# A burst of sums for every group where half embeddings of four fields are met

## The chip, the cores and the metric

The kernel runs on one core of a Trainium2 chip. The metric is the device time of one execution in microseconds (us); the time given for a version is the median of its runs. TensorE (PE in the profile, PEld for its weight loads) does the matrix products, VectorE (DVE) and ScalarE (ACT) read its results from PSUM, GpSimd (POOL) gathers table rows and adds, SyncE (SP) issues the other transfers.

## The reference, cut to what matters

The batch has 512 rows, and each row has 32 fields with an embedding of 64 numbers. Every pair of fields is met through a 64 x 64 matrix of its own, and the 496 numbers go with 16 dense ones through three layers. All of it is in float32.

```python
e = jnp.stack([tbl_0[ids[:, 0]], tbl_1[ids[:, 1]], ..., tbl_31[ids[:, 31]]], axis=1)   # 512 x 32 x 64
row, col = np.triu_indices(32, k=1)
z = jnp.einsum('bni,oni,bno->bn', e[:, row], kernel, e[:, col])                        # 512 x 496
h = jnp.concatenate([z, dense_ctx], axis=1)
h = jnp.maximum(h @ W_top1 + b_top1, 0.0)      # 512 columns
h = jnp.maximum(h @ W_top2 + b_top2, 0.0)      # 256 columns
y = h @ W_top3                                 # 1 column
```

## The kernel before, in words

Everything lies transposed: embedding numbers on the partitions, the batch of 512 along the free dimension. Two fields share a tile `e_pair[:, q]` of 128 partitions, 16 such tiles in all. The fields are renumbered so that six small tables come first (looked up with one-hot matrices, L418); the other 26 are gathered by POOL (L302) and transposed by TensorE (L407) as the main loop needs them.

The main loop (L459) passes over 128 **couples** k. For a couple, TensorE multiplies two field embeddings of tile q by weights from `k_sb` (L474): two matmuls of 64 x 128 weights, one on the upper and one on the lower 64 partitions, into the two banks of one of three slots of `t_ps`. Then VectorE multiplies the slot with the embeddings that are met (L389). TensorE may not start couple k before VectorE is done with couple k-3, whose slot it takes (L467). In the trace, a float32 matmul is two records, so a couple is four PE records at L474.

There are two main kinds of couples. In couples 0 to 71 (and 96, 97, 126, 127) a product meets two whole fields. In the others (QUAD), the tiles `e_quad` hold half embeddings of four fields, 32 partitions each, so that one product meets halves of four fields; first halves go to `prod`, second halves to `half`, and POOL adds the two (L311).

The products must still be summed over partitions. That is a matmul with a selector of 32 columns (L432) that adds into `z_ps`. Couples are gathered in **groups**: a plain group has two couples, a QUAD group four (two of first halves, then two of second halves, so after POOL's additions there are again two tiles to sum). `sum_up(g)` issues four matmuls on four strips of 32 PSUM partitions, eight records in the trace. There are 51 groups; 36 to 41 and 43 to 49 are QUAD groups.

The order of TensorE's work is written out ahead of time. `BURST_AFTER` (L112 to 122) says after which couple TensorE leaves the couples for a **burst** of sums, and of which groups. A group is ready LAG = 3 couples after its end, a QUAD group QUAD_LAG = 10 couples after. A burst is made when BURST = 2 groups are ready, or when a chunk of 32 rows is full. In the burst TensorE waits for the multiplies of a plain group, or for both additions of a QUAD group (L444). `TRANSPOSE_AFTER` places the transposes in the same way. After couple 127 comes the end stage: layer 1 over the finished chunks (L489), the last three groups (48 to 50) as one burst, the rest of layer 1, layer 2 (L517) and layer 3 (L524).

Other waits that hang on this order: VectorE waits for the sums of group g-6 before it writes group g (L378), and for the additions of the third QUAD group before when it writes second halves (L380). ScalarE copies `z_ps` out when a chunk is complete (L327). SP loads `k_sb` in pieces of eight couples, three pieces ahead (L284).

Of the kernel before, what the change touches and what calls it, by code (L numbers as in the profile page):

```python
# [51 lines left out]
GROUPS = []  # L52
# [40 lines left out]
def ends(g):  # L93

    return GROUPS[g][0] + (4 if GROUPS[g][1] else 2)
# [12 lines left out]

LAG, QUAD_LAG, BURST = 3, 10, 2
BURST_AFTER = {}  # L112
_next = 0
for _k in range(NC):
    _ready = _next
    while _ready < NG and ends(_ready) + (QUAD_LAG if GROUPS[_ready][1] else LAG) <= _k + 1:
        _ready += 1
    _ready = min([_ready] + [g for g in range(_next + 1, NG) if GROUPS[g][2] != GROUPS[_next][2]])
    if _ready - _next >= BURST or _ready > _next and GROUPS[_ready - 1][3] + (
            4 if GROUPS[_ready - 1][1] else 2) == CHUNK_ROWS:  # L120
        BURST_AFTER[_k] = range(_next, _ready)
        _next = _ready
# [479 lines left out]
```

## Time and profile before

| | |
|---|---|
| median of 3 runs | 242.89 us (242.4 to 243.16) |
| the profiled execution | 241.95 us, its span 240.1 us |
| TensorE matmul busy | 231.7 us, 96% |
| VectorE busy | 171.0 us, 71% |
| POOL busy | 169.4 us, 71% |
| ScalarE busy | 18.7 us, 8% |
| couples on TensorE (L474) | x512 records |
| sums on TensorE (L432) | x408 records |
| additions on POOL (L311) | 60.7 us, x26 |

The span is from the first to the last instruction; the execution takes 1.85 us more. Matmuls are pipelined, so the records overlap, and a busy TensorE need not be at its best pace: the time from start to start is what counts. In the chain of work that ended last, a piece "x16" at L474 is four couples, "x16" at L432 is two groups, and "x4" at L407 is one transpose of a tile.

### The profile page before, as it was taken

How to read it: one execution, taken by the hardware profiler on the slowest of the kernel's cores; microseconds unless marked ns; L12 is line 12 of the kernel's file. 1: busy time of each engine (PE TensorE's matmuls, PEld its weight loads, DVE VectorE, ACT ScalarE, POOL GpSimd, SP SyncE). 2: the span in 40 equal slices, each digit the busy share in tenths (PEclk: the TensorE clock that was granted, in tenths of full speed). 3: DMA queues.
4: the chain of work that ended last, by engine and by line, in shares of the span. 5: the costliest groups of instructions: out<-in, count | busy, mean ns of one | idle time of the engine just before them, and what ended most of it. 6: DMA issues, size and time to landing. Idle time of an engine off the chain costs nothing.

```text
span 240.1 us, 2851 instructions
## 1 busy us (share of the span) xinstructions
PE 231.7 (96%) x1138; PEld 79.9 (33%) x1138; DVE 171.0 (71%) x182; ACT 18.7 (8%) x31; POOL 169.4 (71%) x134
## 2 busy tenths in 40 slices
PE   7799999888989999999999999999999999999996
PEld 3333342333333333333333333323323323233341
DVE  2899439668668787878878878998998898920011
ACT  2500010000000010000000100000001000000121
POOL 4799777777777777777777767898959888940000
PEclk9999999999999999999999999999999999999999
DMA  2794125525115233422397130440200000000000
GB/s 63 170 272 150 60 55 131 154 63 166 28 36 154 81 103 101 126 66 76 108 361 189 29 117 0 141 121 1 90 0 0 3 0 0 0 0 3 0 0 0
DMA packets 10565, 19.32 MB, mean 80 GB/s; under 512 B 3645, under 2 KB 3901, under 8 KB 10424
## 3 DMA queue, kind: packets, MB, share of 16 engines
q1 hardware_dynamic: 7224, 15.72, 21.8%
q0 software_dynamic: 3328, 3.41, 6.5%
q8 instruction: 9, 0.15, 0.2%
q14 instruction: 4, 0.03, 0.0%
HBM read 15.45 MB, written 0.00 MB: 64 GB/s over the span
## 4 chain that ended last, share of the span: by engine, by line
PE 93%; DMA 3%; ACT 1%; issue 1%; DVE 1%; SPq 0%; DVEq 0%
PE t_ps L474 51%; PE z_ps L432 20%; PE tr_ps L418 7%; PE t_ps L489 4%; PE tr_ps L407 3%; PE t_ps L517 3%; PE z_ps L418 3%; DMA const<-consts 3%; PE tr_ps L489 2%; ACT e_pair L324 1%; PE z_ps L524 1%; DMA idx<-ids 1%; DVE half L389 1%; PE tr_ps L493 0%; SPq L261 0%
## 5 line engine op out<-in xcount | busy, mean ns | idle before, releaser
L302 POOL DMA_INDIRECT rows<-table,idx x104 | 108.5, 1043 | 33.8 <-issue 31.4
L474 PE MATMUL t_ps<-e_pair,k_sb 64*128 64x512 f32 x512 | 125.6, 614 | 3.1 <-ACT e_pair L324 2.7
L389 DVE TENSOR_TENSOR prod<-t_ps,e_pair 128x1024 f32<-128x1024 f32 x76 | 88.6, 1218 | 31.5 <-PE t_ps L474 29.6
L474 PEld LDWEIGHTS t_ps<-e_pair,k_sb 64*128 64x128 f32 x512 | 44.2, 186 | 77.1 <-issue 32.5
L311 POOL TENSOR_TENSOR prod<-prod,half 128x1024 f32<-128x1024 f32 x26 | 60.7, 2367 | 9.6 <-DVE half L389 9.6
L432 PE MATMUL z_ps<-prod,const 128*32 128x512 f32 x408 | 49.0, 598 | 0.0
L389 DVE TENSOR_TENSOR half<-t_ps,e_quad 128x1024 f32<-128x1024 f32 x26 | 30.6, 1216 | 3.9 <-PE t_ps L474 3.8
L389 DVE TENSOR_TENSOR prod<-t_ps,e_quad 128x1024 f32<-128x1024 f32 x26 | 30.5, 1215 | 1.7 <-PE t_ps L474 1.7
L432 PEld LDWEIGHTS z_ps<-prod,const 128*32 128x32 f32 x408 | 10.7, 109 | 33.9 <-issue 23.7
L356 DVE TENSOR_SCALAR e_quad<-prod,row_numbers 125x512 f32<-125x512 f32 x48 | 19.3, 484 | 3.3 <-ACT prod L317 3.3
L324 ACT COPY e_pair<-tr_ps 128x512 f32<-128x512 f32 x14 | 8.2, 587 | 122.8 <-PE tr_ps L407 106.9
L418 PE MATMUL tr_ps<-e_quad,half 125*64 125x512 f32 x64 | 16.0, 658 | 1.6 <-DMA const<-consts 1.6
L395 DVE TENSOR_SCALAR rows<-t_ps,b_sb 128x512 f32<-128x512 f32 x2 | 1.5, 752 | 17.0 <-PE t_ps L489 17.0
L489 PE MATMUL t_ps<-z_sb,w_sb 128*128 128x512 f32 x24 | 10.9, 597 | 0.0
L418 PEld LDWEIGHTS tr_ps<-e_quad,half 125*64 125x64 f32 x64 | 4.9, 153 | 12.4 <-issue 7.0
L407 PEld LDWEIGHTS tr_ps<-const,rows 128*128 128x128 f32 x48 | 5.0, 141 | 9.1 <-issue 9.1
L407 PE MATMUL tr_ps<-const,rows 128*128 128x128 f32 x48 | 7.9, 287 | 0.0
L328 ACT COPY z_sb<-z_ps 128x512 f32<-128x512 f32 x4 | 2.3, 586 | 70.0 <-PE z_ps L432 70.0
L418 PE MATMUL z_ps<-e_quad,half 125*64 125x512 f32 x32 | 7.0, 592 | 0.0
L517 PE MATMUL t_ps<-rows,w_sb 128*128 128x512 f32 x16 | 7.0, 592 | 0.0
L489 PEld LDWEIGHTS t_ps<-z_sb,w_sb 128*128 128x128 f32 x24 | 4.5, 190 | 6.1 <-issue 6.1
L452 PE MATMUL tr_ps<-prod 128*128 128x512 f32 x4 | 3.8, 1101 | 1.5 <-DVE prod L359 1.5
(30 smaller groups left out, 33.4 us busy)
## 6 DMA issues: line engine op xcount, KB each, us to landing
k_sb<-kernel_t SPq DMA_DIRECT2D x16, 512.0 KB, 3.7
e_quad<-e_pair SPq DMA_DIRECT2D x56, 64.0 KB, 2.0
rows<-table,idx POOLq DMA_INDIRECT x104, 2.4
half<-table SPq DMA_DIRECT2D x6, 250.0 KB
w_sb<-w SPq DMA_DIRECT2D x1, 1024.0 KB
w_sb<-w SPq DMA_DIRECT2D x1, 512.0 KB
dense_sb<-dense_t SPq DMA_DIRECT2D x1, 256.0 KB
const<-consts SPq DMA_DIRECT2D x1, 125.0 KB, 6.4
```

The costliest lines, as they stand in the source:

```text
L302: nc.gpsimd.indirect_dma_start(out=rows[:, i // 2, t, EMBED * (i % 2):EMBED * (i % 2 + 1)], out_offset=None, in_=tables[f], in_offset=bass ...
L311: nc.gpsimd.tensor_tensor(to, to, of, ALU.add).then_inc(added, 1)
L324: nc.scalar.copy(e_pair[:, q, :], e_ps(q)).then_inc(e_done, 1)
L356: nc.vector.tensor_scalar(onehot[:, n % OH_RING, :], ids_sb[:, 2 * i + side, :], row_numbers[:, k:k + 1], None, ALU.is_equal).then_inc(one ...
L389: nc.vector.tensor_tensor(ring[:, home(k)].rearrange("p (n b) -> p n b", n=2), t_ps[:, k % T_RING], meets, ALU.mult).then_inc(prod_done, 1)
L407: last = nc.tensor.transpose(e_ps(q)[:, P * t:P * t + P], rows[:, g, t, :], identity)
L418: last = nc.tensor.matmul(e_ps(q)[half], table[:, 2 * i + side, k, :], onehot[:, n % OH_RING, :], start=(k == 0), stop=(k == ROW_CHUNKS - 1))
L432: last = nc.tensor.matmul(z_ps[32 * s:32 * s + 32, :], select, prod[:, slot, bank * BATCH:(bank + 1) * BATCH], start=(row == 0), stop=(row ...
L452: nc.tensor.matmul(tr_ps[:].rearrange("p t b -> p (t b)"), warm[:, 0:P], warm[:, 0:BATCH], start=True, stop=True)
L474: last = nc.tensor.matmul(t_ps[:, k % T_RING, bank, :], k_sb[side, k % (K_RING * K_GROUP), :], e_pair[side, pair, :], start=True, stop=True)
L489: return nc.tensor.matmul(h1_ps[m], w1_sb[:, c, cols], z_sb[:, c, :], start=start, stop=stop)
L517: last = nc.tensor.matmul(h2_ps[m], w2_sb[:, c, m * P:(m + 1) * P], h1_sb[:, c, :], start=(c == 0), stop=(c == HID1 // P - 1))
```

## The change

A burst of sums is made as soon as one group is ready, if the next group to be summed is a QUAD group; for plain groups it stays at two. Everything else in the program is as it was.

```diff
 LAG, QUAD_LAG, BURST = 3, 10, 2
 BURST_AFTER = {}
 _next = 0
@@ -116,7 +117,7 @@
     while _ready < NG and ends(_ready) + (QUAD_LAG if GROUPS[_ready][1] else LAG) <= _k + 1:
         _ready += 1
     _ready = min([_ready] + [g for g in range(_next + 1, NG) if GROUPS[g][2] != GROUPS[_next][2]])
-    if _ready - _next >= BURST or _ready > _next and GROUPS[_ready - 1][3] + (
+    if _ready - _next >= (1 if GROUPS[_next][1] else BURST) or _ready > _next and GROUPS[_ready - 1][3] + (
             4 if GROUPS[_ready - 1][1] else 2) == CHUNK_ROWS:
         BURST_AFTER[_k] = range(_next, _ready)
         _next = _ready
```

Only TensorE's order differs between the two programs (in the changed one, line numbers behind the diff are larger by one). Before, the bursts from couple 72 on were those after couples 74 (groups 34, 35), 89 (36, 37), 97 (38, 39), 105 (40, 41), 111 (42, 43), 119 (44, 45) and 127 (46, 47). Now they are after 74 (34, 35), 85 (36), 89 (37), 93 (38), 97 (39), 101 (40), 105 (41), 111 (42, 43), 115 (44), 119 (45), 123 (46) and 127 (47).

TensorE where the QUAD groups begin, before: a row of the order counts matmuls, two for a couple (L474), four for a group (L432), four for a transpose (L407). The row of 18 holds couples 81 to 89.

```order
L474 MATMUL t_ps<-e_pair,k_sb 128x512 x18
L432 MATMUL z_ps<-prod,const 32x512 x8
L474 MATMUL t_ps<-e_pair,k_sb 128x512 x10
L407 MATMUL tr_ps<-const,rows 128x128 x4
L474 MATMUL t_ps<-e_pair,k_sb 128x512 x6
L432 MATMUL z_ps<-prod,const 32x512 x8
```

The same place now; the first row holds couples 81 to 85.

```order
L475 MATMUL t_ps<-e_pair,k_sb 128x512 x10
L433 MATMUL z_ps<-prod,const 32x512 x4
L475 MATMUL t_ps<-e_pair,k_sb 128x512 x8
L433 MATMUL z_ps<-prod,const 32x512 x4
L475 MATMUL t_ps<-e_pair,k_sb 128x512 x8
L433 MATMUL z_ps<-prod,const 32x512 x4
L475 MATMUL t_ps<-e_pair,k_sb 128x512 x2
L408 MATMUL tr_ps<-const,rows 128x128 x4
L475 MATMUL t_ps<-e_pair,k_sb 128x512 x6
L433 MATMUL z_ps<-prod,const 32x512 x4
```

Groups 36 and 38 have moved four couples ahead, to stand alone; groups 37 and 39 stay after the couple where they were.

TensorE at the last couples, before: couples 112 to 127 with the bursts around them, then layer 1.

```order
L432 MATMUL z_ps<-prod,const 32x512 x8
L474 MATMUL t_ps<-e_pair,k_sb 128x512 x16
L432 MATMUL z_ps<-prod,const 32x512 x8
L474 MATMUL t_ps<-e_pair,k_sb 128x512 x16
L432 MATMUL z_ps<-prod,const 32x512 x8
L489 MATMUL tr_ps<-z_sb,w_sb 128x512 x3
```

The same place now:

```order
L433 MATMUL z_ps<-prod,const 32x512 x8
L475 MATMUL t_ps<-e_pair,k_sb 128x512 x8
L433 MATMUL z_ps<-prod,const 32x512 x4
L475 MATMUL t_ps<-e_pair,k_sb 128x512 x8
L433 MATMUL z_ps<-prod,const 32x512 x4
L475 MATMUL t_ps<-e_pair,k_sb 128x512 x8
L433 MATMUL z_ps<-prod,const 32x512 x4
L475 MATMUL t_ps<-e_pair,k_sb 128x512 x8
L433 MATMUL z_ps<-prod,const 32x512 x4
L490 MATMUL tr_ps<-z_sb,w_sb 128x512 x3
```

The burst of groups 42 and 43 is still one; behind it each group stands alone after four couples, and one group instead of two lies between couple 127 and layer 1.

## Rows read from the trace of the kernel before

**Rows 1.** The page: busy times, and the chain that ended last by engine.

```profile
PE 231.7 (96%) x1138; PEld 79.9 (33%) x1138; DVE 171.0 (71%) x182; ACT 18.7 (8%) x31; POOL 169.4 (71%) x134
...
PE 93%; DMA 3%; ACT 1%; issue 1%; DVE 1%; SPq 0%; DVEq 0%
```

**Rows 2.** Chain in order of time, plain couples: start us, us, what.

```profile
125.89 1.85 PE z_ps L432 x16
127.75 3.63 PE t_ps L474 x16
131.38 1.85 PE z_ps L432 x16
133.23 1.92 PE t_ps L474 x8
```

**Rows 3.** Chain in order of time, from couple 86 to the end stage.

```profile
156.44 1.13 PE t_ps L474 x4
157.57 0.00 issue
157.57 1.13 PE t_ps L474 x4
...
163.94 0.41 issue
...
167.90 0.59 PE tr_ps L407 x4
168.49 2.81 PE t_ps L474 x11
...
211.10 2.77 PE tr_ps L489 x6
213.87 2.58 PE t_ps L489 x6
216.45 2.71 PE z_ps L432 x24
```

**Rows 4.** Chain in order of time, one period of eight couples.

```profile
189.32 1.85 PE z_ps L432 x16
191.18 4.72 PE t_ps L474 x20
...
195.89 1.13 PE t_ps L474 x4
...
197.03 2.26 PE t_ps L474 x8
199.29 1.85 PE z_ps L432 x16
```

**Rows 5.** Timeline of VectorE: start us, us, line, operation, [idle before, releaser].

```profile
149.51 2.35 DVE L389 TENSOR_TENSOR half<-t_ps,e_quad 128x1024 f32<-128x1024 f32 x2
151.77 2.35 DVE L389 TENSOR_TENSOR prod<-t_ps,e_quad 128x1024 f32<-128x1024 f32 x2
...
202.31 2.36 DVE L389 TENSOR_TENSOR half<-t_ps,e_quad 128x1024 f32<-128x1024 f32 x2 [0.82 <-PE t_ps L474]
...
206.85 2.34 DVE L389 TENSOR_TENSOR half<-t_ps,e_quad 128x1024 f32<-128x1024 f32 x2
```

**Rows 6.** Timeline of POOL, the additions.

```profile
145.32 4.67 POOL L311 TENSOR_TENSOR prod<-prod,half 128x1024 f32<-128x1024 f32 x2 [2.59 <-DVE half L389]
150.80 13.96 POOL L311 TENSOR_TENSOR prod<-prod,half 128x1024 f32<-128x1024 f32 x6 [0.81 <-DVE half L389]
...
203.62 9.32 POOL L311 TENSOR_TENSOR prod<-prod,half 128x1024 f32<-128x1024 f32 x4 [0.64 <-DVE half L389]
```

**Rows 7.** Timeline of SP's queue after 160 us: its only row.

```profile
169.58 0.33 SPq L286 DMA_DIRECT2D k_sb<-kernel_t  x1
```

**Rows 8.** The page's groups, weight loads: busy us, mean ns of one.

```profile
L474 PEld LDWEIGHTS t_ps<-e_pair,k_sb 64*128 64x128 f32 x512 | 44.2, 186 | 77.1 <-issue 32.5
...
L432 PEld LDWEIGHTS z_ps<-prod,const 128*32 128x32 f32 x408 | 10.7, 109 | 33.9 <-issue 23.7
```

**Rows 9.** Busy time by engine from 155 to 211 us, then clock, DMA.

```profile
155.00:211.00 56.00, 55.75 (x278) 17.58 (x276) 51.26 (x46) 1.76 (x3) 49.84 (x23) 1.00 0.09 25
```

**Rows 10.** The page's DMA issues: KB each, us to landing.

```profile
k_sb<-kernel_t SPq DMA_DIRECT2D x16, 512.0 KB, 3.7
```

## The prediction

> **What bounds the kernel now.** I read the page's busy times first: TensorE is busy for 96% of the span, and the chain that ended last is 93% TensorE [rows 1]. A busy share near 100% doesn't say that the engine works at its best pace, so the second view is the chain in order of time, where a piece of given work can be compared with the same work elsewhere. "Couple" below is one pass k of the main loop: four t_ps records on TensorE, one multiply on VectorE.
>
> Where plain pairs of fields are met (before couple 72), the chain repeats 3.63 us for four couples (x16) and 1.85 us for a burst of two groups (x16) [rows 2]. That is TensorE's own pace. Two couples between switches take 1.92 there, so a further couple is (3.63 - 1.92) / 2 = 0.86 us, and each block of couples between two other kinds of work carries 3.63 - 4 x 0.86 = 0.20 us for entering and leaving. A burst of three groups takes 2.71 us [rows 3], so a further group is 2.71 - 1.85 = 0.86 us and a burst of one should be 1.85 - 0.86 = 0.99 us.
>
> Where half embeddings of four fields are met, the same engine is slower for equal work. From the burst at 189.32 to that at 199.29 pass 9.97 us: 1.85 for the burst, 4.72 for five couples, then 1.13 and 2.26 for three couples [rows 4]. TensorE's own need is 1.85 + 3.63 + 4 x 0.86 = 8.92. A couple at 1.13 has the pace of VectorE: its multiplies start 151.77 - 149.51 = 2.26 us apart by twos, 1.13 each [rows 5]. There TensorE waits, before couple k, for VectorE to be done with couple k-3 (three t_ps slots), though the row calls it busy. Right after the burst it is the reverse: VectorE stands idle for 0.82 us, waiting for t_ps [rows 5], because TensorE was away for 1.85 us plus the first couple (1.06, by 0.86 + 0.20) and three slots hold less work than the two together and the handover. So each engine waits once in a period for the other. Both have less than 9.97 us of work (8.92, and 8 x 1.13 = 9.04): the burst of two groups is longer than what the three slots can bridge.
>
> **The change part by part.** Only TensorE's order moves. No instruction is added or removed; SP, POOL, ACT and VectorE issue the same instructions with the same waits. The bursts with groups 36/37, 38/39, 40/41, 44/45 and 46/47 are parted: the first group of each comes four couples earlier. Groups 42 and 43 stay one burst, since 42 is a group of pairs and still asks for two. All before couple 85 is untouched.
>
> I sum the stretch from 156.44 (couple 86 begins) to 211.10 (first layer 1 matmul) [rows 3, 4]: 54.66 us. TensorE's own work in it after the change:
> - ten bursts of one group, 36 to 41 and 44 to 47: 10 x 0.99 = 9.90;
> - one burst of two, 42 and 43: 1.85;
> - nine blocks of four couples (86-89, 90-93, 98-101, 102-105, 108-111, 112-115, 116-119, 120-123, 124-127): 9 x 3.63 = 32.67;
> - couple 94 alone, 0.86 + 0.20 = 1.06; couples 95-97, 1.92 + 0.86 = 2.78 (2.81 in the trace [rows 3]); couples 106-107, 1.92;
> - two transposes, 2 x 0.59 = 1.18 [rows 3].
> Sum 51.36, with 42 couples and twelve groups in it, as before. By the same prices the old order needs 49.7: five switches fewer, at 0.33 each (0.99 - 0.86 for the burst, 0.20 for the block). So about 4.9 us of the old 54.66 are waits, and the new order pays 1.65 of own work to lose them.
>
> Can the waits really go? VectorE needs 4 x 1.13 = 4.52 us for four couples, TensorE 3.63 + 0.99 = 4.62. TensorE is now the slower by 0.1 and the slots stay near half full, so it should not wait. The absence that VectorE must bridge shrinks from 1.85 + 1.06 = 2.91 to 0.99 + 1.06 = 2.05 us, under two multiplies (2.26). One stop stays: VectorE's 0.41 us marked "issue" at 163.94, in couple 90, which nothing in the trace explains [rows 3]. It may recur; I leave all of it in, since TensorE now has no lead of its own to hide it. Bounds of this term: 0 and 0.41.
>
> Gain: 54.66 - 51.36 = 3.3, less 0.4, 2.9 us.
>
> The groups' additions on POOL feed the bursts. The two additions of a group take 9.32 / 2 = 4.66 us (13.96 / 3 = 4.65) [rows 6], a hair above TensorE's 4.62, so POOL may fall behind by 0.04 per group, 0.2 us over six. It has room: the additions of 37 to 39 run from 150.80 for 13.96, so those of 38 end two thirds through, at 160.1; the new burst 38 comes after couple 93, about 166. Group 36's were done at 145.32 + 4.67 = 149.99, its burst now comes at 156.5. Near 6 us each, and no burst moves past its sums of pairs. Behind the wait on TensorE's queue stand the next couples, and behind them VectorE and POOL, so a late addition would stop everything; I cost it at nothing because of the 6 us.
>
> The end stage is TensorE's own chain from 211.10 on. It shifts as a whole unless something is late: the last additions end at 203.62 + 9.32 = 212.94 and the burst that needs them begins at 216.45 [rows 3, 6]. Moved by 2.9 it begins at 213.6, and the additions, which follow VectorE's couples, move by 1.8 to 2.1 too. Even unmoved they would be in time. The second layer 1 block (213.87) waits for couple 125, whose multiply, the second of the last row, ends at 206.85 + 2.34 = 209.19 [rows 5]. The kernel_t loads follow the couples; the last is issued at 169.58 [rows 7], 24 couples before its use and a load takes 3.7 us to land [rows 10].
>
> What a switch costs could be worse than summed, as no burst of one group exists in the trace. From below: 0.86, the price of a further group (ten times 0.13, 1.3, but VectorE's 4.52 would then hold each of nine blocks, so the gain is larger by 9 x 0.1 = 0.9). From above: 1.85, the price of two, if a burst's cost didn't depend on its groups (10 x 0.86 = 8.6 us worse). I take 0.99, because what a burst costs beyond 0.86 for each group, 0.13, is the size of a weight load: z_ps loads take 109 ns each, t_ps loads 186 [rows 8]. Likewise a block's 0.20 is one unhidden t_ps load.
>
> The granted clock stands at 1.00 through the stretch [rows 9], 2.4 GHz, and TensorE is given less idle time than before, so the clock has no term.
>
> On the same switches a page can be weighed. In the Trainium skill, TensorE: Matmul & The Clock Gate, section "LDWEIGHTS (loading the stationary operand)", a load lasts its columns divided by 1.2 ns: 27 ns for the selector's 32 columns, 107 for kernel_t's 128. By it a parted burst would cost 0.13 instead of 0.33, and the gain would be an estimated 1.0 us larger, 3.9 (VectorE's 4.52 left aside). The trace doesn't agree: 109 and 186 ns for these loads. I go by the trace.
>
> **Time.** The profiled execution took 241.95 us, 1.85 more than its span of 240.1; 241.95 - 2.9 = 239.05. The median of the runs is 242.89, 0.94 above the profiled one, so the forecast is 242.89 - 2.9 = 240.0.
>
> **The rivals.**
> 1. *The waits only shrink.* The margin between the engines is 0.1 us in 4.6, so a small handshake could leave a waited couple in every second block. A waited couple costs 1.13 - 0.86 = 0.27, and the 1.06 handover behind it 0.1; with VectorE idle for the same time elsewhere, I put 0.37 on each of nine blocks: 3.3 x half = 1.7. Gain 1.2: 241.7. For it: couples 86 and 87, far from any burst, run at 1.13 each [rows 3], so VectorE's pace is met as soon as TensorE has nothing else to do. Against: TensorE's need is above VectorE's in each parted block. Where it took all nine blocks the gain would be gone (2.9 - 3.3 = -0.4): no change, 243.
> 2. *Single bursts are dear.* All ten need both passes' selector loads and then a reload of t_ps weights. The point from which it decides is 0.99 + 2.9 / 10 = 1.28 us for a burst of one. Halfway between 0.99 and 1.85, at 1.42, ten cost 4.3 more: slower by 1.4, 244.3. For it: no row shows one group alone. Against: the first group of a burst of two and of three pays the same switch, and 0.13 is all that it leaves.
> 3. *The gain is handed back at the end*, if POOL's additions or the last multiplies became the bound: TensorE could then save only what lies between 212.94 and 216.45, 3.5 us. More than 2.9, so it bites only together with the larger gain; 239.4 at best. That is inside the forecast's range.
>
> **How the numbers follow.** Forecast and its near variants (stall gone, 3.3; switches dearer by 0.05, 2.4) 0.76, alone 239.2 to 240.9. Rival 1 0.13, with a third of it at no change; rival 2 0.05; the rest 0.06 is spread over small effects of either sign around no change, the spread of the runs (242.4 to 243.16) among them. No change is within 0.3% here, 0.7 us, about what a measurement of this kernel can tell. Faster 0.76 + 0.09 + 0.02 = 0.87, same 0.08, slower 0.05. The range 238.8 to 241.8 takes in the low bound of a burst (240.0 - 0.9) with 0.3 for the spread of the runs, and above it rival 1's 241.7; it leaves out rival 2 and the cases of no change.
>
> **What would show it.** After the change, chain pieces of 3.6 us (x16) between bursts near 1.0 us (x8) in the stretch past 160; no pair "4.7, 1.13, 2.26" save perhaps once; VectorE's idle of 0.8 us only behind groups 42 and 43; the first layer 1 matmul at about 208.2; bursts waiting for POOL nowhere. The forecast fails if a single burst takes 1.3 or more (rival 2), if x4 pieces of 1.13 remain in most blocks (rival 1), or if the layer 1 stretch after 208 holds a wait.

## The result, and the profile after

The changed kernel has a median of 239.42 us (239.14 to 240.31, 4 runs) against 242.64 (242.23 to 243.16, 4 runs) before: the ratio is 0.9872, with a 95% interval of 0.9839 to 0.9906, some 3.1 us less. Some executions of a kernel take over 1.5% longer than its fastest, the kernel before among them, and the ratios leave these out. The forecast was 2.9 less, 240.0 against the 242.89 known then; of the 0.6 between 240.0 and 239.42, 0.25 lies in the kernel before, whose median is now 242.64. The profiled execution's span is 237.3 us, 2.8 below 240.1.

The page's busy times, where [rows 1] stood:

```profile
PE 228.8 (96%) x1138; PEld 80.1 (34%) x1138; DVE 171.5 (72%) x182; ACT 18.7 (8%) x31; POOL 170.9 (72%) x134
```

TensorE's share is 96% as before, so the share says nothing of the gain. Its busy time fell by 2.9 us with the same 1138 matmul records: a couple that waits for a slot of `t_ps` counts as busy, so the waits that went were booked as work.

The chain in order of time of the changed kernel shows it (start us, us, what). These lines answer to [rows 3, 4]:

```profile
163.24 0.41 issue
...
172.48 3.63 PE t_ps L475 x16
176.11 1.00 PE z_ps L433 x8
177.11 3.63 PE t_ps L475 x16
...
187.92 1.85 PE z_ps L433 x16
189.78 3.63 PE t_ps L475 x16
193.41 0.99 PE z_ps L433 x8
194.41 3.63 PE t_ps L475 x16
198.04 0.99 PE z_ps L433 x8
...
208.30 2.77 PE tr_ps L490 x6
```

Four couples take 3.63 us, the time that they take where plain pairs are met, and a burst of one group takes 0.99 to 1.00. The pieces of 1.13 (a couple at VectorE's pace) are gone behind couple 93. From the burst at 193.41 to that at 198.04 pass 4.63 us for four couples and one group, 9.26 for eight and two; before it was 9.97.

VectorE's timeline in the same kernel, where [rows 5] stood (the bracket is idle time before a row, and what ended it):

```profile
163.65 2.36 DVE L390 TENSOR_TENSOR half<-t_ps,e_quad 128x1024 f32<-128x1024 f32 x2 [0.38 <-issue]
...
169.81 1.22 DVE L390 TENSOR_TENSOR half<-t_ps,e_quad 128x1024 f32<-128x1024 f32 x1 [0.35 <-PE t_ps L475]
...
173.68 2.36 DVE L390 TENSOR_TENSOR prod<-t_ps,e_quad 128x1024 f32<-128x1024 f32 x2 [0.38 <-PE t_ps L475]
...
185.42 2.35 DVE L390 TENSOR_TENSOR half<-t_ps,e_quad 128x1024 f32<-128x1024 f32 x2 [0.15 <-PE t_ps L475]
...
190.95 2.36 DVE L390 TENSOR_TENSOR half<-t_ps,e_quad 128x1024 f32<-128x1024 f32 x2 [0.91 <-PE t_ps L475]
...
195.58 2.36 DVE L390 TENSOR_TENSOR half<-t_ps,e_quad 128x1024 f32<-128x1024 f32 x2
...
200.21 2.36 DVE L390 TENSOR_TENSOR half<-t_ps,e_quad 128x1024 f32<-128x1024 f32 x2
```

The large idle of VectorE remains only behind the one burst of two groups (0.91). The last row begins with couple 120, the first behind a burst of one (group 45), and has no bracket. Its row starts 200.21 - 195.58 = 4.63 after that of couple 116: VectorE, which could do four couples in 4.52, now follows TensorE's pace in gaps too small for a bracket.

For the comparisons below I use one stretch of every kernel: from the start of couple 75 (its row in TensorE's timeline) to the first matmul of layer 1 in the chain. What lies before it differs by up to 1.3 us between profiles for other reasons. TensorE's timeline gives its start, 144.93 before and here:

```profile
144.98 5.94 PE L475 MATMUL t_ps<-e_pair,k_sb 64*128 64x512 f32 x24
```

The stretch took 211.10 - 144.93 = 66.17 us before and takes 208.30 - 144.98 = 63.32 now: 2.85 less, the whole gain.

### The profile page after: what moved, and what is told of

It is laid out like the page before. It is cut to its first block, busy times and chain, and to the rows that moved or that the text cites. A ratio compares the mean times of both kernels' runs of the same rounds, so it can differ in the third digit from the quotient of the medians.

```text
span 237.3 us, 2851 instructions
## 1 busy us (share of the span) xinstructions
PE 228.8 (96%) x1138; PEld 80.1 (34%) x1138; DVE 171.5 (72%) x182; ACT 18.7 (8%) x31; POOL 170.9 (72%) x134
## 4 chain that ended last, share of the span: by engine, by line
PE 88%; DVE 8%; issue 2%; ACT 2%; DVEq 0%
PE t_ps L475 44%; PE z_ps L433 19%; PE tr_ps L419 7%; PE t_ps L490 4%; DVE prod L390 4%; PE t_ps L518 3%; PE z_ps L419 3%; DVE half L390 3%; PE tr_ps L408 3%; PE tr_ps L490 2%; PE tr_ps L453 2%; DVE e_quad L357 1%; ACT e_pair L325 1%; PE z_ps L525 1%; ACT prod L318 0%
## 5 line engine op out<-in xcount | busy, mean ns | idle before, releaser
L303 POOL DMA_INDIRECT rows<-table,idx x104 | 110.1, 1059 | 33.8 <-issue 31.4
L475 PE MATMUL t_ps<-e_pair,k_sb 64*128 64x512 f32 x512 | 122.6, 608 | 2.9 <-ACT e_pair L325 2.7
L475 PEld LDWEIGHTS t_ps<-e_pair,k_sb 64*128 64x128 f32 x512 | 45.1, 186 | 73.1 <-issue 41.3
L433 PE MATMUL z_ps<-prod,const 128*32 128x512 f32 x408 | 50.0, 599 | 0.0
L433 PEld LDWEIGHTS z_ps<-prod,const 128*32 128x32 f32 x408 | 10.2, 109 | 34.7 <-issue 25.3
```

Source lines behind the costliest of these rows:

```text
L303: nc.gpsimd.indirect_dma_start(out=rows[:, i // 2, t, EMBED * (i % 2):EMBED * (i % 2 + 1)], out_offset=None, in_=tables[f], in_offset=bass ...
L433: last = nc.tensor.matmul(z_ps[32 * s:32 * s + 32, :], select, prod[:, slot, bank * BATCH:(bank + 1) * BATCH], start=(row == 0), stop=(row ...
L475: last = nc.tensor.matmul(t_ps[:, k % T_RING, bank, :], k_sb[side, k % (K_RING * K_GROUP), :], e_pair[side, pair, :], start=True, stop=True)
```

## The experiments

**Which bursts carry the gain.** In e1 only the first three pairs of groups stay parted, in e2 only the last two.

```diff
-    if _ready - _next >= (1 if GROUPS[_next][1] else BURST) or ...                   # the changed kernel
+    if _ready - _next >= (1 if GROUPS[_next][1] and _next < 42 else BURST) or ...   # e1
+    if _ready - _next >= (1 if GROUPS[_next][1] and _next > 42 else BURST) or ...   # e2
```

> Of the five parted bursts only the first three stay parted (groups 36 to 41); 44/45 and 46/47 are bursts of two again. Theory (each burst of two is longer than what three t_ps slots bridge, so every one costs its own waits, about 1 us in eight couples, against 0.33 for a switch): about half the gain, span 238.7, that is 1.4 below the kernel before; single bursts of 1.00 between blocks of 3.63 up to couple 111, then the old picture after it: 4.7 for five couples, then 1.13 pieces, and VectorE idle for 0.8 after bursts 44/45. Rival (the gain comes from the end, one group less between couple 127 and layer 1, and from the sums being early there): no gain, 240.1.

> The mirror image: groups 36 to 41 in bursts of two, 44 to 47 in bursts of one. Theory of the three slots: span 238.7, 1.4 below the kernel before, the two halves adding up to the whole 2.8. Rival (the gain sits at the end): the whole 2.8 here, 237.3.

Ratios to the kernel before: 0.9943 (0.9921 to 0.9964) and 0.9932 (0.9902 to 0.9963), 1.4 and 1.6 us less. The stretch is 210.24 - 145.52 = 64.72 in e1 and 211.00 - 146.25 = 64.75 in e2, so 1.45 and 1.42 below before. They add up to 2.87, against 2.85 for the change. The chain of e1 has both pictures in one kernel:

```profile
176.66 0.99 PE z_ps L433 x8
177.65 3.63 PE t_ps L475 x16
...
188.46 1.85 PE z_ps L433 x16
190.31 4.72 PE t_ps L475 x20
...
195.03 1.13 PE t_ps L475 x4
...
198.42 1.85 PE z_ps L433 x16
...
210.24 2.77 PE tr_ps L490 x6
```

and VectorE's timeline of e1 has the old idle behind each of the two bursts of two at the end:

```profile
191.49 2.36 DVE L390 TENSOR_TENSOR half<-t_ps,e_quad 128x1024 f32<-128x1024 f32 x2 [0.92 <-PE t_ps L475]
...
201.45 2.35 DVE L390 TENSOR_TENSOR half<-t_ps,e_quad 128x1024 f32<-128x1024 f32 x2 [0.82 <-PE t_ps L475]
```

The rival that puts the gain at the end of the loop falls: e2 has the same end as the change, and half the gain.

**Size or place of the burst.** e3 is the kernel before with one number changed.

```diff
-LAG, QUAD_LAG, BURST = 3, 10, 2
+LAG, QUAD_LAG, BURST = 3, 6, 2
```

> The kernel before with QUAD_LAG 6 instead of 10: bursts of two stay, but each comes four couples earlier (after couples 85, 93, 101, 107, 115, 123), so groups 36, 38, 44 and 46 are summed at the places that the change gives them, or earlier. Theory (size of the burst, not its place): no change against before, span 240.1 within 0.3, with as many 1.13 pieces and idles of 0.8 on VectorE. Rival (earliness of the sums, one burst less before layer 1): 2 to 3 us faster, 237.3 to 238.

Ratio 0.9973 (0.9949 to 0.9996); the stretch is 211.63 - 146.06 = 65.57, 0.60 less than before. It was to be no change, and is a small gain, far from 2.85. VectorE's timeline of e3 keeps an idle after each burst; four of its rows:

```profile
160.59 2.36 DVE L389 TENSOR_TENSOR half<-t_ps,e_quad 128x1024 f32<-128x1024 f32 x2 [0.82 <-PE t_ps L474]
...
189.25 1.22 DVE L389 TENSOR_TENSOR half<-t_ps,e_quad 128x1024 f32<-128x1024 f32 x1 [1.41 <-POOL prod L311]
...
199.21 2.35 DVE L389 TENSOR_TENSOR half<-t_ps,e_quad 128x1024 f32<-128x1024 f32 x2 [0.82 <-PE t_ps L474]
...
209.17 2.35 DVE L389 TENSOR_TENSOR half<-t_ps,e_quad 128x1024 f32<-128x1024 f32 x2 [0.82 <-PE t_ps L474]
```

The expectation had left out that the stop of 0.4 at couple 90 doesn't show in e3; e9 prices it at 0.33, over half of the 0.60. The rest, about 0.3, stays open. e3 has as many bursts and as many blocks of couples as the kernel before, so no switch is saved. Its waits lie elsewhere: the last burst stands after couple 123, so that couples 124 to 127 take 3.63 us in the chain, while the transpose directly ahead of the burst after couple 107 lengthens TensorE's absence and VectorE idles for 1.41. (That row names POOL, but the four couples behind the burst begin at 188.07 in the chain and the first takes 1.06, so the matmuls of couple 108 end at 189.13, 0.12 before the multiply, as elsewhere.) No run takes these apart.

**Longer bursts.**

```diff
-    if _ready - _next >= (1 if GROUPS[_next][1] else BURST) or ...
+    if _ready - _next >= (3 if GROUPS[_next][1] else BURST) or ...
```

> Bursts of three groups of four couples (36-38, 39-41, 44-46), 47 with the last groups. Theory: TensorE is away for 2.71 + 1.06 = 3.8 us, more than the slots bridge, so VectorE idles for 1.6 to 1.8 us after each instead of 0.8, and TensorE waits longer in between; three switches fewer save 1.0, the waits cost more: span 241.4, 1.3 slower than before. Rival (what counts is the number of switches): 1 us faster than before, 239.1.

Ratio 1.0036 (1.0013 to 1.0059), 0.9 us slower than before. VectorE's timeline of e4:

```profile
169.66 1.23 DVE L390 TENSOR_TENSOR half<-t_ps,e_quad 128x1024 f32<-128x1024 f32 x1 [1.68 <-PE t_ps L475]
...
185.45 2.35 DVE L390 TENSOR_TENSOR prod<-t_ps,e_quad 128x1024 f32<-128x1024 f32 x2 [1.68 <-PE t_ps L475]
```

The idle is 1.68, as expected (1.6 to 1.8): one group more in the burst, 0.86 more idle. The size of the loss is smaller than the 1.3 expected. The stretch is 211.29 - 145.22 = 66.07, 0.10 less than before, and the last burst has four groups instead of three, 0.86 more: together 0.76. Part of the miss is the stop at couple 90 again, which e4 doesn't show; the rest is not priced. Fewer switches did not pay.

**Where nothing waits.** e5 makes bursts of one everywhere.

```diff
-    if _ready - _next >= (1 if GROUPS[_next][1] else BURST) or ...
+    if _ready - _next >= 1 or ...
```

> Bursts of one group everywhere, in the plain stage (groups 0 to 35, 18 more bursts) and for 42 and 43 too. Theory: in the plain stage four couples and two groups take TensorE 5.49 us and VectorE 4.52, so nothing waits there that a shorter burst could free, and each parting costs its 0.33: 18 x 0.33 + 0.4 = 6.3 at most, less where TensorE waits for rows anyway in the first 80 us; span 241.8 to 243.6 against 237.3 for the change. Rival (shorter bursts smooth the handover wherever they stand): 237.3 or less.

Ratio 1.0097 (1.0062 to 1.0133): 0.0225 above that of the change, 5.5 us; span 243.4. The sum had been 6.3 at most; for 19 more bursts, 5.5 is 0.29 each instead of 0.33. So the same edit that gains 2.85 in the last third costs 5 to 6 us in the rest, where TensorE needs 5.49 us for four couples and two groups and VectorE 4.52.

**What a block of couples costs, and what a longer absence does.** In e6 (on the changed kernel) and e7 (on the kernel before) transposes are moved to stand directly before a burst.

```diff
 for _q in range(4, PAIRS):
-    TRANSPOSE_AFTER.setdefault(FIRST_OF[_q] - 1 - (LEAD if _q >= LEAD_FROM else 0), []).append(_q)
+    _k = FIRST_OF[_q] - 1 - (LEAD if _q >= LEAD_FROM else 0)
+    if _q >= LEAD_FROM and _q < 13:        # e7: _q != 13
+        _k = max(_b for _b in BURST_AFTER if _b <= _k)
+    TRANSPOSE_AFTER.setdefault(_k, []).append(_q)
```

> The changed kernel, with the transposes of tiles 8, 9, 11 and 12 moved one or two couples ahead to stand directly before a burst. Theory (TensorE sets the pace there and a block of couples costs 0.20 beside its couples): four blocks fewer, 4 x 0.20 = 0.8 us faster than the change, span 236.5. Rival (the 0.20 is paid at the transpose wherever it stands, or the rows come too late): 237.3 or slower.

> The kernel before, with the transposes of tiles 8, 9, 11, 12, 14 and 15 directly before a burst of two. In the plain stage this saves 0.8. Where four fields are met it makes TensorE's absence longer: 0.59 + 1.85 + 1.06 = 3.5 us before bursts 36/37 and 40/41. Theory of the three slots: the stretch from couple 86 to layer 1 grows from 54.66 to 55.6 though TensorE's own work in it shrinks by 0.4; VectorE idles for 1.4 after those two bursts; the whole is 240.1 - 0.8 + 0.9 = 240.2. Rival (only the number of switches counts): 238.9.

e7 shows what the longer absence does: its stretch is 212.25 - 145.14 = 67.11, 0.94 longer than before, though TensorE has less to do in it, and its timeline has VectorE idle for 1.41 where 1.4 was expected:

```profile
185.70 2.35 DVE L392 TENSOR_TENSOR prod<-t_ps,e_quad 128x1024 f32<-128x1024 f32 x2 [1.41 <-PE t_ps L477]
```

At the other place, couple 90, it idles for 1.78, where the stop stands too. The ratio is 1.0002 (0.9969 to 1.0035): the two effects cancel, as summed. What counts is TensorE's absence from the couples, not what fills it.

Three absences, each from TensorE's leaving to the end of its first couple back, can now be set beside the idle that followed: 1.85 + 1.06 = 2.91 and 0.82 before, 0.59 + 1.85 + 1.06 = 3.50 and 1.41 in e7, 2.71 + 1.06 = 3.77 and 1.68 in e4. Each idle is the absence less 2.09. So three full slots bridge 2.09 us here, not the 2.26 of two multiplies that the prediction compared with, and a burst of one, 0.99 + 1.06 = 2.05, passes under it by 0.04.

e6 has 0.9839 (0.9801 to 0.9877) against 0.9872 of the change, 0.8 us less, the size expected. But the two intervals overlap, and the ratio rests on two executions of five, 238.59 and 238.67 us. The other three took 243.47 to 246.88, so that the median, 243.47, is above that of the change: as it stands, the move doesn't pay. (In e7, which moves the same four transposes, three of ten took 247.93 to 249.15.) The profiled execution of e6 is one of the long ones (span 245.0) and shows what made it long. POOL's timeline, TensorE's, and the busy times by stretches (columns as in [rows 9]) show it:

```profile
11.33 13.55 POOL L306 DMA_INDIRECT rows<-table,idx  x1 [0.31 <-issue]
...
79.67 1.09 PE L411 MATMUL tr_ps<-const,rows 128*128 128x128 f32 x4 [6.27 <-DMA rows<-table,idx]
80.69 3.64 PE L436 MATMUL z_ps<-prod,const 128*32 128x512 f32 x16
...
75.00:80.00 5.00, 0.33 (x2) 0.36 (x3) 0.32 (x1) 0.00 (x0) 3.78 (x5) 0.79 0.61 166
80.00:85.00 5.00, 5.00 (x22) 1.46 (x22) 0.00 (x0) 0.58 (x1) 3.78 (x5) 0.53 0.13 30
85.00:90.00 5.00, 5.00 (x34) 1.61 (x30) 4.35 (x4) 0.00 (x0) 3.78 (x5) 1.00 0.12 26
```

One gather took 13.55 us, all later ones came late, and the transpose that had been moved earlier waited 6.27 us for its rows. TensorE was all but idle from 75 to 80, then its granted clock fell to 0.53 (near the level of 1.2 GHz), so that a burst of two took 3.57 instead of 1.85 in the chain, and came back to 1.00 from 85 on.

**POOL's margin.** e8 is the changed kernel with QUAD_LAG 4 instead of 10.

> The changed kernel with QUAD_LAG 4 instead of 10: each group of four couples is summed six couples earlier, while POOL's second addition is just being made. Theory: POOL's additions of a group end 4.66 + 0.1 after its first second half is there, TensorE comes 0.4 to 0.9 us too early for nearly every group, and while it waits the couples behind it wait too: span 242.7, 5 us slower than the change, with PEld z_ps waiting for POOL some ten times. Rival (POOL keeps up, a late addition is bridged by the slots): 237.3 to 238.

Ratio 1.0099 (1.0061 to 1.0137), span 243.0 where 242.7 was expected. The waits from 155 to 215 us (engine, line, waited for: us in total, times, longest):

```profile
PEld z_ps L433 <- POOL prod L312: 12.6, 10, 1.7
...
PE z_ps L433 <- POOL prod L312: 4.2, 8, 0.9
```

So a late addition is not bridged. In the changed kernel no TensorE row waits for POOL, though POOL is full there: its timeline has ten additions back to back,

```profile
150.85 23.44 POOL L312 TENSOR_TENSOR prod<-prod,half 128x1024 f32<-128x1024 f32 x10 [0.80 <-DVE half L390]
```

2.34 us each. The 6 us of lag hide it.

**The stop at couple 90.** e9 is the changed kernel with two instructions more at the head of VectorE's program.

```diff
+            for i in range(2):
+                nc.vector.memset(spare[:, 4 * i:4 * i + 4], 0.0)
             nc.vector.memset(warm[:, 0:BATCH], 0.0).then_inc(warm_set, 1)
```

> The changed kernel with two tiny memsets more at the head of VectorE's program (some 0.1 us, while it waits for ids anyway). It asks what the stop of 0.4 us is that VectorE's multiply of couple 90 shows in this kernel and the one before, 0.48 after the end of its matmuls instead of 0.12, and that was not there when couple 90 found VectorE with work in hand (bursts of three, or QUAD_LAG 6 or 4). Theory: the stop belongs to a place in VectorE's instruction stream and shows only if VectorE stands waiting there; two instructions more move it to couple 89 or 88, where VectorE has two couples in hand, and it is hidden: couple 90 follows its matmuls by 0.12, the stretch from couple 86 to layer 1 is 0.3 shorter, span 237.0. Rival: it belongs to couple 90 and its semaphores: still there, 237.3.

The stop is gone. In VectorE's timeline of e9 couples 88 to 91 follow each other without a bracket, where the changed kernel had 0.38:

```profile
161.51 2.35 DVE L393 TENSOR_TENSOR prod<-t_ps,e_quad 128x1024 f32<-128x1024 f32 x2
163.87 2.36 DVE L393 TENSOR_TENSOR half<-t_ps,e_quad 128x1024 f32<-128x1024 f32 x2
```

The stretch is 208.55 - 145.56 = 62.99, 0.33 below the change. The ratio, 0.9876 (0.9838 to 0.9915), can't tell so little. Couple 90 and its semaphores are the same in both kernels, so they are not the cause; what VectorE waits for at that place no row names. The stretch is steady enough for this: it is 63.31 us in e10 and in e11 below, which have the stop, and 63.00 in e12, which has the two instructions and no stop.

**A better version.** These three start from the changed kernel. e6 suggested moving the transposes later instead, where the rows are there and a burst covers ScalarE's copy.

```diff
+    _k = FIRST_OF[_q] - 1 - (LEAD if _q >= LEAD_FROM else 0)
+    if _q in (8, 9, 11, 12):
+        _k = min(_b for _b in BURST_AFTER if _b >= _k)
+    if _q in (5, 7):                       # e11; e12: (4, 5, 7), and the memsets of e9
+        _k = max(_b for _b in BURST_AFTER if _b <= _k)
+    TRANSPOSE_AFTER.setdefault(_k, []).append(_q)
```

> The changed kernel with the transposes of tiles 8, 9, 11 and 12 moved two couples later, to stand directly before the next burst (after couples 30, 38, 58 and 70), one couple ahead of their first use. Theory: four blocks of couples fewer at 0.20 each, the copy of ScalarE (0.6) is covered by the burst of 1.85 behind the transpose, and the gathered rows are never late: span 236.5, 0.8 below the change, and no run some 5 to 8 us longer, as moving them earlier had. Rival (the first couple then waits for the copy): 237.3 or more.

> The same, and the transposes of tiles 5 and 7 one couple earlier, directly before the bursts after couples 10 and 22. In the changed kernel each of these two is followed by 0.68 us in which TensorE waits for ScalarE's copy. Theory: 2 x (0.20 + 0.68) = 1.8 less, span 234.8. Rival: the rows of those tiles are not there yet one couple earlier; POOL's gather of tile 7 ends at issue 39, which stood between 54 and 65 us in the profiles so far and needs up to 4 us to land, so in the late ones nothing is gained or more is lost: 236.5 or more, with a wider spread of runs.

> The kernel of e11 with the transpose of tile 4 one couple earlier too (directly before the burst after couple 6) and the two tiny memsets of e9 at VectorE's head. Theory: another 0.88 for tile 4 (0.20 for a block, 0.68 for the copy that the burst now covers) and 0.3 for the stop at couple 90: span 234.7, median 236.2. Rival (the rows of tile 4 or 7 come too late in some runs, since one of POOL's first gathers takes 4 to 14 us): a median of 237 or more, and single runs some us longer.

| | median | ratio to before | 95% interval | span |
|---|---|---|---|---|
| the change | 239.42 | 0.9872 | 0.9839 to 0.9906 | 237.3 |
| e10 | 239.08 | 0.9846 | 0.9819 to 0.9874 | 236.7 |
| e11 | 237.4 | 0.9771 | 0.9742 to 0.9799 | 235.9 |
| e12 | 236.2 | 0.9759 | 0.9728 to 0.979 | 233.7 |

e12 is the fastest, 5.8 us below the kernel before by its ratio, and its median is what was expected. e10's step of 0.6 us against 0.8 expected is within its interval; one of its six executions took 242.94, so the part of its expectation that speaks of long runs is not settled. e11's span misses the expected 234.8 by 1.1, though its ratio stands 2.45 us below that of the change (2.5 expected). The median of e12 meets 236.2, while its ratio is only 0.0012 below that of e11, 0.3 us instead of 1.2, so these runs don't tell e11 and e12 apart. e12's chain shows what they were for:

```profile
40.30 0.59 PE tr_ps L416 x4
40.89 1.85 PE z_ps L441 x16
42.74 3.63 PE t_ps L483 x16
46.38 0.59 PE tr_ps L416 x4
46.96 1.85 PE z_ps L441 x16
...
57.08 0.60 PE tr_ps L416 x4
57.69 0.02 issue
57.71 0.59 ACT e_pair L331
```

The transposes of tiles 4 and 5 pass straight into a burst; the one of tile 6, left where it was, is still followed by ScalarE's copy with TensorE standing.

## Why the prediction was right, point by point

- *Both engines wait in turn, because a burst of two outlasts three slots.* Shown for the burst's side: bursts of three make the idle 1.68 (e4), a transpose ahead of a burst 1.41 (e7), moving the burst changes little (e3), and the gain divides with the parted bursts (e1, e2). The number of slots was three in every run. The margin was thinner than the prediction said, 2.05 against 2.09 and not 2.26; a burst a little dearer would have left VectorE a small idle.
- *A burst of one costs 0.99.* It took 0.99 to 1.00; rival 2 needed 1.28. That the 0.13 of a burst and the 0.20 of a block are weight loads that nothing hides was argued from their size, and no run tests it.
- *A block of four costs 3.63.* Shown in the chain after.
- *The sum 51.36 and 0.4 for the stop: 2.9 less.* The stretch lost 2.85. The stop recurred at 163.24 with 0.41 in the chain, but e9, where it is gone, is only 0.33 shorter. e9's stretch is 66.17 - 62.99 = 3.18 below the one before, where the sum without the stop said 3.3. So the stop was taken 0.07 too high and TensorE's own work 0.12 too low (bursts of 1.00, and 3.68 for couples 108 to 111): two small misses that partly cancel.
- *POOL has 6 us to spare.* Its additions ran back to back for 23.44 us and no burst waited; e8, which takes the lag away, lost 5.5 us.
- *The end stage shifts as a whole.* It did: 2.77, 2.58, 2.71 as in [rows 3], 2.8 earlier. POOL's last additions, which rival 3 feared, end at 192.26 + 18.62 = 210.88 in its timeline, 2.8 before the burst at 213.64 that needs them.
- *VectorE's idle only behind groups 42 and 43.* Missed. Idles of 0.35, 0.38 and 0.15 stand also at couples 95, 98 and 108, near the transposes. I had counted VectorE against blocks of four couples; where a transpose splits a block in two (94, then 95 to 97) TensorE needs 0.79 more for the same four. They cost nothing, since TensorE set the pace, and its longer time was in the sum as its own work.
- *Rival 1, the waits only shrink,* did not come: no x4 piece of 1.13 remains behind couple 93, so the margin of 0.1 between the engines was enough.
- *The weight loads.* They take 186 ns each here, as before, by their row on the profile's page:

```profile
L475 PEld LDWEIGHTS t_ps<-e_pair,k_sb 64*128 64x128 f32 x512 | 45.1, 186 | 73.1 <-issue 41.3
```

The Trainium skill, TensorE: Matmul & The Clock Gate, section "LDWEIGHTS (loading the stationary operand)", gives columns divided by 1.2 ns, 107 for this one. By that rule the gain would have been an estimated 3.9; it was 2.85. The trace doesn't agree, and the measurement decides.

## What to carry to other kernels

When two engines hand work over through a few slots and one of them leaves for other work, compare the length of its absence, with the handover behind it, with what the slots bridge (2.09 us with three slots of 1.13 here): beyond that both engines lose, though each is busy on the page. Split the detour only there; where the leaving engine is the bound anyway, each split costs its switch (5.5 us for 19 of them here). Small detours may be put side by side where there is slack, so that the later one covers a copy that the first needs.

## What was not expected of the hardware

Among POOL's first gathers one takes far longer than the others. In the profiles of before, the change and e6 it took 9.59, 11.97 and 13.55 us where its neighbours took 0.94 to 1.28; in e12 the longest was 1.68. The rows of before and of the change, in POOL's timelines:

```profile
12.84 9.59 POOL L302 DMA_INDIRECT rows<-table,idx  x1 [0.30 <-issue]
```

```profile
9.66 11.97 POOL L303 DMA_INDIRECT rows<-table,idx  x1 [0.30 <-issue]
```

All later gathers start later by about that, and with them come the rows that TensorE transposes. In e6 the transpose of tile 8, two couples earlier, met them too soon. e11 and e12 moved those of tiles 4, 5 and 7 one couple earlier, and none of their eleven executions was long; but their profiled ones had no gather above 3.65 us, so the risk is not ruled out there. What holds the gather was not tried.

VectorE's stop of 0.4 us showed only where it stood waiting at couple 90 (not in e3 and e4, where it had work in hand), and went away with two instructions more ahead of it (e9, e12).
